# Two buffers of y with the bias added in place, a three-instruction scale and shift, and another order of steps on every engine of a graph-attention kernel

## The chip, the cores and the metric

The kernel runs on one core of one Trainium2 chip. The metric is the device time of one execution in microseconds (us), the median of three runs. Its engines are named as the profile names them: PE (TensorE matmul), PEld (its weight loads), DVE (VectorE), ACT (ScalarE), POOL (GpSimd) and SP (SyncE, which here only issues DMAs).

## The reference, cut to what matters

For 128 images of 128 tokens by 512 features, two layers follow each other, each with a residual and a layernorm:

```python
# layer 0, per image
alpha = (x @ wq0) @ (x @ wk0).T              # 128 x 128
alpha = softmax(relu(alpha) * (adj != 0), axis=1)
y = layernorm(x + alpha @ (x @ w0))
# layer 1, per image: 16 heads of 32
q, k, v = y @ Wq + bq, y @ Wk + bk, y @ Wv + bv
s = where(adj == 0, -inf, q @ k.T / sqrt(32))
out = layernorm(y + softmax(s) @ v @ Wo + bo)
```

Inputs and outputs are float32.

## The kernel before, in words

Every matrix product is made of three float16 products: each operand is written as a high part (HI) and the rest (LO), and PE adds high by high, high by low and low by high. Each result in PSUM is therefore read twice: ACT writes its HI part, then DVE writes LO as value minus HI.

The images go in 32 groups of four. A group passes through these steps, where the first number of a step is the slice of 128 output columns, the image of the group, or the softmax quad (0 to 15, four quads of heads for each of four images):

- layer 0: `t` (four jobs, x times the folded weight W_A), `alpha` (two), softmax (`alpha`, `p0r`, `p0` on ACT and DVE), `z` (four, x weighted with p0), `g` (four, times W_0). DVE's `g` adds x (L828, which also frees `x_sb`), then takes mean and variance with bn_stats (L831) and bn_aggr (L833) into `ln0`.
- POOL's `g` turns them into scale and shift (`scale_and_shift`, L891 to L896, four instructions on 128x1), ACT's `norm0` applies them in place in `y_sb` (L660), ACT's `y_parts` writes HI of y (L671), POOL's `y_parts` writes LO (L900), and SP's `yT` (L405) turns both parts by a DMA transpose.
- POOL's `residual1` (L916) writes y plus the bias bo into a second tensor, `yb`.
- layer 1: `q`, `k`, `v` (four jobs each on PE), `S` (scores of one image, four PSUM banks), `sm` (DVE, mask and maximum), `exp` (ACT, four heads), `rc` (DVE, reciprocal), `nm` (POOL, L904, multiplies by it), `P` (HI on ACT, L698; LO on DVE, L714), `pT` (DMA transpose on SP), `PV` (PE), `o` (ACT and DVE), `fin` (PE, times W_O; DVE adds `yb`, L869, then takes bn_stats and bn_aggr), `fin` on POOL (scale and shift), `norm1` (ACT, then SP's store).

PE's 24 jobs of 12 matmuls of 512 columns (`t`, `g`, `q`, `k`, `v`, `fin`) hold most of its time.

The order on each engine is a list written out by hand: PE_ORDER, ACT_ORDER, DVE_ORDER, POOL_ORDER, SP_ORDER. Its entries are (step, number, age): in round p the engine does that step for group p minus age. An engine runs its list strictly in order, and a step whose semaphore isn't there holds back all that is behind it. So while PE does `g` of group p, it also does `S` and `PV` of group p-1 and `fin` of group p-2 and p-1. The text calls p "this group".

What is shared, and so decides who waits:

- seven PSUM banks (`ring`) are handed out in PE's order, each job takes the bank of the job seven turns before, and PE waits until DVE has freed it (`f_free`; `sm_ready` for scores). `PV` has a bank of its own, whose four quads of an image are read by `o`.
- `x_sb` has one buffer: the load of image k of the next group waits for DVE's `g` of image k of this one.
- `p_p` and `pT` have four slots: `P` (HI) of quad n waits for the transpose of quad n-4, `pT` of quad n for `PV` of quad n-4. `z_sb` has two: DVE's `fin` waits for the store of the image two before.
- `yT` has one buffer: the first `yT` of a group waits until PE has done `v` of image 3 of the group before.
- PE's first `q` of a group waits for all four `yT`.

```python
                elif what == "yT":
                    sp.wait_ge(ylo_ready, image(g, k + 1))
                    ...
                    elif k == 0:
                        for reader, last in (("q", KT - 1), ("k", KT - 1), ("v", sizes[g - 1] - 1)):
                            sp.wait_ge(f_full, jobs_done(g - 1, reader, last))
```

Of the kernel before, what the change touches and what calls it, by code (L numbers as in the profile page):

```python
# [942 lines left out]
```

## Time and profile before

| | |
|---|---|
| runs timed | 2504.72, 2505.02, 2504.98 us; median 2504.98 |
| profiled execution, its own time | 2507.24 us |
| its span, first to last instruction | 2505.4 us |
| mean granted TensorE clock | 0.993 of full speed |
| busy: PE, DVE, ACT, POOL | 2429.6, 2090.5, 1963.7, 1269.8 us |
| DMA queue of the loads, stores and transposes | 59% of 16 engines' span |

Busy time is the time in which an engine has an instruction in flight. The span is cut by the 32 groups: from one group's first `g` on PE to the next it takes 75.76 us in the middle of the run. Idle time of an engine is put down to the instruction it stood before and to what that instruction waited for.

### The profile page before, as it was taken

The numbers are of one execution on the slowest core, as the hardware profiler recorded it, in microseconds if no ns is written. First come the engines' busy times: TensorE is split into PE (matmuls) and PEld (weight loads), VectorE is DVE, ScalarE is ACT, GpSimd is POOL, SyncE is SP. The second block draws the span as 40 slices with busy tenths as digits, with TensorE's granted clock in tenths as the row PEclk, the third lists the DMA queues.
The fourth block names the chain that finished last, engine by engine and source line by source line (L and its number), as shares of the span: only waits on it lengthen the run. The fifth ranks groups of instructions, "written<-read, shape, count | busy, mean of one in ns | idle before, by whom it ended". The sixth has DMA issues, their size and how long they took to land.

```text
span 2505.4 us, 70006 instructions
## 1 busy us (share of the span) xinstructions
PE 2429.6 (97%) x24648; PEld 1248.0 (50%) x24648; DVE 2090.5 (83%) x7508; ACT 1963.7 (78%) x6286; POOL 1269.8 (51%) x1800
## 2 busy tenths in 40 slices
...
GB/s 179 63 112 119 130 113 110 116 125 119 119 121 98 113 133 123 105 120 114 117 120 129 113 109 115 127 119 119 114 110 110 133 123 105 121 113 117 128 91 119
DMA packets 888046, 293.22 MB, mean 117 GB/s; under 512 B 834832, under 2 KB 851216, under 8 KB 887696
## 3 DMA queue, kind: packets, MB, share of 16 engines
...
## 4 chain that ended last, share of the span: by engine, by line
PE 65%; POOL 11%; DVE 8%; ACT 6%; issue 5%; DMA 4%; SPq 0%; ACTq 0%; POOLq 0%; DVEq 0%
PE ring L428 49%; PE ring L434 7%; POOL y_p L900 4%; DMA yT<-y_p 4%; PE ring L439 3%; PE pv_bank L580 3%; DVE sm L849 3%; ACT e L688 3%; POOL ln L894 2%; PE ring L566 2%; DVE ln L831 2%; DVE y_sb L828 2%; POOL yb L916 2%; POOL ln L896 1%; ACT y_sb L660 1%
## 5 line engine op out<-in xcount | busy, mean ns | idle before, releaser
L904 POOL TENSOR_TENSOR e<-e,einv 128x512 f32<-128x512 f32 x512 | 586.1, 1155 | 967.1 <-DVE einv L860 966.8
L688 ACT ACTIVATE e<-sm,nmax 128x128 f32<-128x128 f32 x2048 | 793.3, 393 | 7.5 <-DVE nmax L849 7.5
L849 DVE CUSTOM_DVE_ANT_0 sm<-ring,maskb 128x128 f32<-128x128 f32 x2048 | 461.2, 282 | 35.4 <-PE ring L566 35.3
L714 DVE SCALAR_TENSOR_TENSOR p_p<-e,p_p 128x512 f16<-128x512 f32 x512 | 447.1, 879 | 49.7 <-ACT p_p L698 47.9
L698 ACT ACTIVATE p_p<-e 128x512 f16<-128x512 f32 x512 | 316.2, 625 | 182.4 <-DMA pT<-p_p 139.7
L688 ACT ACTIVATION_READ_ACCUMULATOR e<-sm,nmax 128x1 f32 x2048 | 394.5, 193 | 0.0
L428 PE MATMUL ring<-yT,W_Q 128*128 128x512 f16 x1536 | 349.4, 381 | 30.8 <-DMA yT<-y_p 30.8
L428 PE MATMUL ring<-W_V,yT 128*128 128x512 f16 x1536 | 350.3, 381 | 6.3 <-DMA yT<-y_p 5.5
L428 PE MATMUL ring<-xT,W_A 128*128 128x512 f16 x1536 | 347.5, 379 | 0.7 <-DMA xT<-x_p 0.7
L428 PE MATMUL ring<-yT,W_K 128*128 128x512 f16 x1536 | 341.9, 379 | 0.0
L434 PE MATMUL ring<-W_O,oT 128*128 128x512 f16 x1024 | 247.2, 385 | 10.7 <-ACT oT L705 9.3
L428 PEld LDWEIGHTS ring<-yT,W_Q 128*128 128x128 f16 x1536 | 146.1, 98 | 217.0 <-issue 48.3
L434 PE MATMUL ring<-W,bT 128*128 128x512 f16 x1024 | 242.2, 379 | 0.0
L428 PEld LDWEIGHTS ring<-yT,W_K 128*128 128x128 f16 x1536 | 148.9, 98 | 184.9 <-issue 8.7
L428 PEld LDWEIGHTS ring<-W_V,yT 128*128 128x128 f16 x1536 | 148.0, 98 | 185.6 <-DMA yT<-y_p 13.0
L428 PEld LDWEIGHTS ring<-xT,W_A 128*128 128x128 f16 x1536 | 144.8, 98 | 175.0 <-DMA xT<-x_p 2.9
L660 ACT ACTIVATE y_sb<-y_sb,ln 128x512 f32<-128x512 f32 x128 | 104.5, 816 | 153.1 <-POOL ln L896 153.1
L837 DVE SCALAR_TENSOR_TENSOR qk<-ring,bqk,qk 128x512 f16<-128x512 f32 x256 | 181.7, 744 | 39.4 <-ACT qk L632 39.1
L916 POOL TENSOR_TENSOR yb<-y_sb,bo_all 128x512 f32<-128x512 f32 x128 | 177.8, 1389 | 52.2 <-DVE z_sb L869 52.2
L630 ACT ACTIVATE bT<-ring 128x512 f16<-128x512 f32 x256 | 151.8, 593 | 54.4 <-PE ring L428 45.5
L714 DVE SCALAR_TENSOR_TENSOR bT<-ring,bT 128x512 f16<-128x512 f32 x256 | 171.8, 687 | 13.9 <-ACT bT L630 13.9
L632 ACT ACTIVATE qk<-ring,bqk 128x512 f16<-128x512 f32 x256 | 167.1, 679 | 19.9 <-PE ring L428 16.1
...
## 6 DMA issues: line engine op xcount, KB each, us to landing
x_sb<-in_x SPq DMA_DIRECT2D x128, 256.0 KB, 2.6
out_x<-z_sb SPq DMA_DIRECT2D x128, 256.0 KB, 3.0
...
pT<-p_p SPq DMA_TRANSPOSE x512, 3.3
xT<-x_p SPq DMA_TRANSPOSE x128, 2.9
yT<-y_p SPq DMA_TRANSPOSE x128, 2.9
...
```

Source lines behind the costliest of these rows:

```text
L428: mm = pe.matmul(bank, left(a), right(b), start=(k == 0 and n == 0), stop=(k == of - 1 and n == 2))
L434: pe.matmul(bank, left(a), right(b), start=(k == 0 and n == 0), stop=False)
L630: i = act.activation(dst, src, ACT.Copy, scale=scale)
L632: i = act.activation(dst, src, ACT.Identity, bias=bias, scale=scale)
L660: act.activation(y_sb[:, k, :], y_sb[:, k, :], ACT.Identity, bias=ln0[:, k, 10:11], scale=ln0[:, k, 9:10]).then_inc(y_ready, 1)
L688: act.activation(e1[:, softmax(g, k) % E_BUFS, h, :], sm[:, softmax(g, k) % SM_BUFS, h, :], ACT.Exp, scale=-1.0, bias=nmax[:, softmax(g, k ...
L698: act.activation(p_p[:, softmax(g, k) % P_BUFS, HI, :], e1[:, softmax(g, k) % E_BUFS, :, :].rearrange("p h m -> p (h m)"), ACT.Copy, scale ...
L714: return dve.scalar_tensor_tensor(out=dst, in0=src, scalar=scale, in1=hi, op0=ALU.mult, op1=ALU.subtract)
L837: dve.scalar_tensor_tensor(out=qk[:, n, LO, k, 0:toks], in0=front_bank(g, what, k)[:, 0:toks], scalar=bqk[:, n, k:k + 1], in1=qk[:, n, HI, ...
L849: last = dve.tensor_tensor_reduce(out=sm[:, softmax(g, k) % SM_BUFS, h, :], in0=s_bank(g, n, quad)[:, h * P:(h + 1) * P], in1=maskb[:, n, ...
L904: pool.tensor_tensor(e1[:, n, :, :], e1[:, n, :, :], einv[:, n, :].unsqueeze(2).to_broadcast([P, 4, P]), ALU.mult).then_inc(e_normed, 1)
L916: pool.tensor_tensor(yb[:, k, :], y_sb[:, k, :], bo_all[:, :], ALU.add).then_inc(yb_ready, 1)
```

## The change: what it does

- `y_sb` gets two buffers, taken in turn by the groups, and `yb` is gone. `residual1` adds the bias in place in `y_sb`. It now waits for POOL's own `y_parts` of that image (the last reader of the plain y) in place of `norm0` and of `fin` of the group before. DVE's `g` no longer waits for `residual1` of the group before, but for `fin` two groups before. DVE's `fin` reads `y_sb`.
- `scale_and_shift` has three instructions: the product of the mean with -1 (L892) goes into the last one. It is used by POOL's `g` and `fin`, eight times a group. One constant and its memset go.
- All five orders are new. The work in them is the same.

```diff
 PE_ORDER = [
-    ("S", 0, 1), ("PV", 8, 2), ("PV", 9, 2), ("PV", 10, 2), ("PV", 11, 2), ("t", 1, 0), ("S", 1, 1), ("t", 2, 0),
-    ("t", 3, 0), ("fin", 2, 2), ("alpha", 0, 0), ("alpha", 1, 0), ("v", 1, 1), ("v", 2, 1), ("z", 0, 0), ("z", 1, 0),
-    ("z", 2, 0), ("z", 3, 0), ("PV", 12, 2), ("PV", 13, 2), ("PV", 14, 2), ("PV", 15, 2), ("S", 2, 1), ("g", 0, 0),
-    ("g", 1, 0), ("fin", 3, 2), ("g", 2, 0), ("g", 3, 0), ("v", 3, 1), ("PV", 0, 1), ("PV", 1, 1), ("PV", 2, 1),
-    ("PV", 3, 1), ("S", 3, 1), ("fin", 0, 1), ("v", 0, 0), ("q", 0, 0), ("k", 0, 0), ("k", 1, 0), ("k", 2, 0),
-    ("PV", 4, 1), ("PV", 5, 1), ("PV", 6, 1), ("PV", 7, 1), ("q", 1, 0), ("k", 3, 0), ("q", 2, 0), ("q", 3, 0),
-    ("fin", 1, 1), ("t", 0, -1),
+    ("q", 3, 1), ("k", 0, 1), ("k", 1, 1), ("k", 2, 1), ("k", 3, 1), ("fin", 1, 2), ("PV", 8, 2), ("PV", 9, 2),
+    ("PV", 10, 2), ("PV", 11, 2), ("S", 0, 1), ("t", 0, 0), ("t", 1, 0), ("S", 1, 1), ("t", 2, 0), ("t", 3, 0),
+    ("fin", 2, 2), ("alpha", 0, 0), ("alpha", 1, 0), ("v", 1, 1), ("v", 2, 1), ("z", 0, 0), ("z", 1, 0), ("z", 2, 0),
+    ("z", 3, 0), ("PV", 12, 2), ("PV", 13, 2), ("PV", 14, 2), ("PV", 15, 2), ("S", 2, 1), ("g", 0, 0), ("g", 1, 0),
+    ("g", 2, 0), ("fin", 3, 2), ("g", 3, 0), ("v", 3, 1), ("PV", 0, 1), ("PV", 1, 1), ("PV", 2, 1), ("PV", 3, 1),
+    ("S", 3, 1), ("fin", 0, 1), ("v", 0, 0), ("q", 0, 0), ("q", 1, 0), ("q", 2, 0), ("PV", 4, 1), ("PV", 5, 1),
+    ("PV", 6, 1), ("PV", 7, 1),
 ]
 ACT_ORDER = [
...
-    ("P", 1, 1), ("P", 2, 1), ("exp", 3, 1), ("alpha", 0, 0), ("alpha", 1, 0), ("p0", 0, 0), ("p0", 1, 0),
-    ("v", 1, 1), ("v", 2, 1), ("z", 0, 0), ("z", 1, 0), ("z", 2, 0), ("z", 3, 0), ("o", 3, 2), ("exp", 4, 1),
-    ("P", 3, 1), ("exp", 5, 1), ("exp", 6, 1), ("P", 4, 1), ("norm1", 2, 2), ("exp", 7, 1), ("norm0", 0, 0),
-    ("y_parts", 0, 0), ("P", 5, 1), ("norm0", 1, 0), ("y_parts", 1, 0), ("norm0", 2, 0), ("y_parts", 2, 0),
-    ("o", 0, 1), ("norm0", 3, 0), ("y_parts", 3, 0), ("v", 3, 1), ("exp", 8, 1), ("x_parts", 0, -1),
-    ("x_parts", 1, -1), ("P", 6, 1), ("P", 7, 1), ("exp", 9, 1), ("P", 8, 1),
+    ("q", 0, 1), ("exp", 11, 2), ("q", 1, 1), ("norm1", 3, 3), ("P", 9, 2), ("x_parts", 2, 0), ("exp", 12, 2),
+    ("P", 10, 2), ("o", 1, 2), ("P", 11, 2), ("exp", 13, 2), ("P", 12, 2), ("q", 2, 1), ("x_parts", 3, 0),
+    ("exp", 14, 2), ("k", 0, 1), ("q", 3, 1), ("k", 1, 1), ("P", 13, 2), ("exp", 15, 2), ("k", 2, 1), ("P", 14, 2),
+    ("norm1", 0, 2), ("P", 15, 2), ("k", 3, 1), ("o", 2, 2), ("exp", 0, 1), ("t", 0, 0), ("exp", 1, 1), ("exp", 2, 1),
+    ("t", 1, 0), ("t", 2, 0), ("exp", 3, 1), ("t", 3, 0), ("P", 0, 1), ("alpha", 0, 0), ("P", 1, 1), ("alpha", 1, 0),
+    ("norm1", 1, 2), ("v", 1, 1), ("p0", 0, 0), ("p0", 1, 0), ("exp", 4, 1), ("v", 2, 1), ("z", 0, 0), ("z", 1, 0),
+    ("z", 2, 0), ("z", 3, 0), ("P", 2, 1), ("o", 3, 2), ("P", 3, 1), ("exp", 5, 1), ("exp", 6, 1), ("norm0", 0, 0),
+    ("y_parts", 0, 0), ("x_parts", 0, -1), ("P", 4, 1), ("exp", 7, 1), ("norm0", 1, 0), ("y_parts", 1, 0),
+    ("P", 5, 1), ("norm0", 2, 0), ("y_parts", 2, 0), ("norm1", 2, 2), ("exp", 8, 1), ("o", 0, 1), ("norm0", 3, 0),
+    ("y_parts", 3, 0), ("v", 3, 1), ("P", 6, 1), ("exp", 9, 1), ("P", 7, 1), ("v", 0, 0), ("exp", 10, 1), ("P", 8, 1),
+    ("x_parts", 1, -1),
 ]
 DVE_ORDER = [
...
-    ("P", 0, 1), ("t", 2, 0), ("t", 3, 0), ("sm", 6, 1), ("fin", 2, 2), ("alpha", 0, 0), ("alpha", 1, 0),
-    ("sm", 7, 1), ("p0r", 0, 0), ("rc", 3, 1), ("p0r", 1, 0), ("p0", 0, 0), ("p0", 1, 0), ("P", 1, 1), ("v", 1, 1),
-    ("v", 2, 1), ("z", 0, 0), ("z", 1, 0), ("z", 2, 0), ("z", 3, 0), ("o", 3, 2), ("P", 2, 1), ("rc", 4, 1),
-    ("P", 3, 1), ("sm", 8, 1), ("rc", 5, 1), ("sm", 9, 1), ("g", 0, 0), ("g", 1, 0), ("sm", 10, 1), ("fin", 3, 2),
-    ("g", 2, 0), ("P", 4, 1), ("rc", 6, 1), ("rc", 7, 1), ("sm", 11, 1), ("g", 3, 0), ("o", 0, 1), ("P", 5, 1),
+    ("P", 14, 2), ("q", 3, 1), ("k", 2, 1), ("k", 3, 1), ("P", 15, 2), ("fin", 1, 2), ("sm", 0, 1), ("sm", 1, 1),
...
+    ("rc", 2, 1), ("P", 0, 1), ("alpha", 0, 0), ("alpha", 1, 0), ("p0r", 0, 0), ("rc", 3, 1), ("P", 1, 1),
+    ("p0r", 1, 0), ("v", 1, 1), ("p0", 0, 0), ("p0", 1, 0), ("fin", 2, 2), ("rc", 4, 1), ("v", 2, 1), ("z", 0, 0),
+    ("z", 1, 0), ("z", 2, 0), ("z", 3, 0), ("o", 3, 2), ("P", 2, 1), ("sm", 8, 1), ("rc", 5, 1), ("g", 0, 0),
+    ("P", 3, 1), ("g", 1, 0), ("sm", 9, 1), ("g", 2, 0), ("sm", 10, 1), ("P", 4, 1), ("rc", 6, 1), ("fin", 3, 2),
+    ("rc", 7, 1), ("g", 3, 0), ("P", 5, 1), ("sm", 11, 1), ("o", 0, 1), ("rc", 8, 1), ("P", 6, 1), ("v", 3, 1),
...
 POOL_ORDER = [
-    ("nm", 15, 2), ("fin", 1, 2), ("residual1", 1, 1), ("nm", 0, 1), ("nm", 1, 1), ("nm", 2, 1), ("nm", 3, 1),
-    ("fin", 2, 2), ("nm", 4, 1), ("residual1", 2, 1), ("nm", 5, 1), ("g", 0, 0), ("residual1", 3, 1), ("g", 1, 0),
-    ("y_parts", 0, 0), ("g", 2, 0), ("y_parts", 1, 0), ("g", 3, 0), ("y_parts", 2, 0), ("y_parts", 3, 0),
+    ("nm", 1, 1), ("fin", 1, 2), ("nm", 2, 1), ("nm", 3, 1), ("residual1", 1, 1), ("fin", 2, 2), ("nm", 4, 1),
+    ("g", 0, 0), ("nm", 5, 1), ("g", 1, 0), ("y_parts", 0, 0), ("g", 2, 0), ("nm", 6, 1), ("nm", 7, 1),
+    ("y_parts", 1, 0), ("g", 3, 0), ("y_parts", 2, 0), ("y_parts", 3, 0), ("fin", 3, 2), ("nm", 8, 1),
+    ("residual1", 2, 1), ("nm", 9, 1), ("nm", 10, 1), ("residual1", 3, 1), ("residual1", 0, 0), ("nm", 11, 1),
...
 SP_ORDER = [
-    ("pT", 12, 1), ("adj", 0, -2), ("pT", 13, 1), ("norm1", 0, 1), ("adjT", 0, -1), ("pT", 14, 1), ("pT", 15, 1),
-    ("pT", 0, 0), ("norm1", 1, 1), ("pT", 1, 0), ("pT", 2, 0), ("load", 0, -2), ("load", 1, -2), ("load", 2, -2),
-    ("pT", 3, 0), ("load", 3, -2), ("yT", 0, -1), ("yT", 1, -1), ("yT", 2, -1), ("yT", 3, -1), ("pT", 4, 0),
-    ("pT", 5, 0), ("pT", 6, 0), ("norm1", 2, 1), ("pT", 7, 0), ("pT", 8, 0), ("norm1", 3, 1), ("xT", 0, -2),
-    ("pT", 9, 0), ("xT", 1, -2), ("pT", 10, 0), ("xT", 2, -2), ("xT", 3, -2), ("pT", 11, 0),
+    ("xT", 2, -1), ("pT", 11, 1), ("xT", 3, -1), ("adjT", 0, -1), ("pT", 12, 1), ("pT", 13, 1), ("norm1", 0, 1),
+    ("pT", 14, 1), ("pT", 15, 1), ("load", 0, -2), ("pT", 0, 0), ("norm1", 1, 1), ("pT", 1, 0), ("load", 1, -2),
+    ("pT", 2, 0), ("pT", 3, 0), ("yT", 0, -1), ("yT", 1, -1), ("yT", 2, -1), ("yT", 3, -1), ("pT", 4, 0),
+    ("pT", 5, 0), ("adj", 0, -2), ("load", 2, -2), ("pT", 6, 0), ("pT", 7, 0), ("norm1", 2, 1), ("norm1", 3, 1),
+    ("load", 3, -2), ("pT", 8, 0), ("xT", 0, -2), ("pT", 9, 0), ("xT", 1, -2), ("pT", 10, 0),
 ]
@@ scale_and_shift (POOL), used for g and fin
                     pool.tensor_scalar(ln[:, 8:9], ln[:, 7:8], eps, shrink, ALU.add, ALU.mult).then_inc(moments, 1)
-                    pool.tensor_tensor(ln[:, 10:11], ln[:, 6:7], mone[:, :], ALU.mult).then_inc(moments, 1)
-                    pool.wait_ge(moments, 2 * value)
+                    pool.wait_ge(moments, value)
                     pool.tensor_tensor(ln[:, 9:10], ln[:, 8:9], mhalf[:, :], ALU.pow).then_inc(rstd, 1)
                     pool.wait_ge(rstd, value)
-                    pool.tensor_tensor(ln[:, 10:11], ln[:, 10:11], ln[:, 9:10], ALU.mult).then_inc(shift, 1)
+                    pool.tensor_scalar(ln[:, 10:11], ln[:, 6:7], -1.0, ln[:, 9:10], ALU.mult, ALU.mult).then_inc(shift, 1)
@@ DVE, step g
-                    if g:
-                        dve.wait_ge(yb_ready, image(g - 1, k + 1))
+                    if g > 1:
+                        dve.wait_ge(f_free, freed(g - 2, "fin", k))
@@ POOL, step residual1
-                    pool.wait_ge(y_ready, image(g, k + 1))
-                    if g:
-                        pool.wait_ge(f_free, freed(g - 1, "fin", k))
-                    else:
+                    pool.wait_ge(ylo_ready, image(g, k + 1))
+                    if g == 0:
                         pool.wait_ge(bo_ready, 1)
-                    pool.tensor_tensor(yb[:, k, :], y_sb[:, k, :], bo_all[:, :], ALU.add).then_inc(yb_ready, 1)
+                    pool.tensor_tensor(y_sb[:, g % 2, k, :], y_sb[:, g % 2, k, :], bo_all[:, :], ALU.add).then_inc(yb_ready, 1)
```

SP's list is one round behind the others: its `load` of age -2 is the next group's x, its `yT` of age -1 this group's, its `pT` of age 0 the group before.

## Rows read from the trace of the kernel before

**Rows 1.** The page's part 1: busy us, share, instructions.

```profile
PE 2429.6 (97%) x24648; PEld 1248.0 (50%) x24648; DVE 2090.5 (83%) x7508; ACT 1963.7 (78%) x6286; POOL 1269.8 (51%) x1800
```

**Rows 2.** Waits of PE from 84 to 2420 us: total us, times, longest.

```profile
PE ring L428 <- DMA yT<-y_p: 30.4, 32, 2.1
PE ring L434 <- ACT oT L705: 6.1, 28, 1.1
```

**Rows 3.** PE in order of time, one round: start, duration, [idle before].

```profile
1256.40 1.90 PE L434 MATMUL ring<-W,bT 128*128 128x512 f16 x8
...
1266.77 1.89 PE L434 MATMUL ring<-W,bT 128*128 128x512 f16 x8
...
1272.04 0.85 PE L580 MATMUL pv_bank<-pT,v_p 128*32 128x128 f16 x48
1273.85 1.90 PE L434 MATMUL ring<-W_O,oT 128*128 128x512 f16 x8 [0.17 <-ACT oT L705]
...
1280.11 2.75 PE L428 MATMUL ring<-yT,W_Q 128*128 128x512 f16 x12 [0.91 <-DMA yT<-y_p]
...
1327.82 2.84 PE L428 MATMUL ring<-p,x_p 128*128 128x128 f16 x48
...
1332.16 1.90 PE L434 MATMUL ring<-W,bT 128*128 128x512 f16 x8
```

**Rows 4.** The chain of work into that `q`: start, us, what.

```profile
1266.20 1.27 POOL yb L916
...
1274.39 0.83 ACT y_sb L660
...
1275.95 1.17 POOL y_p L900
...
1277.14 2.73 DMA yT<-y_p
```

**Rows 5.** DVE in order of time, same round.

```profile
1261.42 0.68 DVE L828 SCALAR_TENSOR_TENSOR y_sb<-ring,x_sb 128x512 f32<-128x512 f32 x1
...
1262.87 0.18 DVE L833 BATCH_NORM_AGGREGATE ln<-ln 128x2 f32<-128x6 f32 x1
...
1265.37 0.69 DVE L869 SCALAR_TENSOR_TENSOR z_sb<-ring,yb 128x512 f32<-128x512 f32 x1
...
1274.43 1.58 DVE L714 SCALAR_TENSOR_TENSOR p_p<-e,p_p 128x512 f16<-128x512 f32 x1
...
1326.22 1.24 DVE L714 SCALAR_TENSOR_TENSOR p<-e,st,p 128x128 f16<-128x128 f32 x4
```

**Rows 6.** POOL in order of time, same round.

```profile
1270.70 0.19 POOL L892 TENSOR_TENSOR ln<-ln,mone 128x1 f32<-128x1 f32 x1
1270.97 0.55 POOL L894 TENSOR_TENSOR ln<-ln,mhalf 128x1 f32<-128x1 f32 x1
...
1274.31 1.16 POOL L900 TENSOR_TENSOR y_p<-y_sb,y_p 128x512 f16<-128x512 f32 x1
```

**Rows 7.** ACT: `o`, and one quad of `exp`, its first and last instruction.

```profile
1273.21 0.58 ACT L705 ACTIVATE oT<-pv_bank 128x512 f16<-128x512 f32 x1
...
1276.26 0.39 ACT L688 ACTIVATE e<-sm,nmax 128x128 f32<-128x128 f32 x1
...
1277.70 0.19 ACT L688 ACTIVATION_READ_ACCUMULATOR e<-sm,nmax 128x1 f32 x1
```

**Rows 8.** SP's queue in order of time, merged by line.

```profile
1262.13 5.89 SPq L387 DMA_DIRECT2D x_sb<-in_x  x3
...
1272.20 6.16 SPq L405 DMA_TRANSPOSE yT<-y_p  x4
```

**Rows 9.** PE: first wait of the loop, and the longest inside it.

```profile
65.82 5.30 PE L428 MATMUL ring<-W_V,yT 128*128 128x512 f16 x12 [4.84 <-DMA yT<-y_p]
...
747.29 4.44 PE L428 MATMUL ring<-yT,W_Q 128*128 128x512 f16 x12 [2.09 <-DMA yT<-y_p]
```

**Rows 10.** Busy time by stretch: PE, PEld, DVE, ACT, POOL; clock.

```profile
2420.00:2505.00 85.00, 64.59 (x744) 29.77 (x744) 65.33 (x257) 65.93 (x237) 44.20 (x64) 0.88 0.62 119
```

More of the change, by code:

```diff
@@ L42 @@
 PE_ORDER = [
[7 rows of a table removed]
[7 rows of a table added]
 ]
 ACT_ORDER = [
[11 rows of a table removed]
[7 rows of a table added]
+    ("y_parts", 0, 0), ("x_parts", 0, -1), ("P", 4, 1), ("exp", 7, 1), ("norm0", 1, 0), ("y_parts", 1, 0),
+    ("P", 5, 1), ("norm0", 2, 0), ("y_parts", 2, 0), ("norm1", 2, 2), ("exp", 8, 1), ("o", 0, 1), ("norm0", 3, 0),
+    ("y_parts", 3, 0), ("v", 3, 1), ("P", 6, 1), ("exp", 9, 1), ("P", 7, 1), ("v", 0, 0), ("exp", 10, 1), ("P", 8, 1),
+    ("x_parts", 1, -1),
 ]
 DVE_ORDER = [
[13 rows of a table removed]
[13 rows of a table added]
 ]
 POOL_ORDER = [
-    ("nm", 15, 2), ("fin", 1, 2), ("residual1", 1, 1), ("nm", 0, 1), ("nm", 1, 1), ("nm", 2, 1), ("nm", 3, 1),
-    ("fin", 2, 2), ("nm", 4, 1), ("residual1", 2, 1), ("nm", 5, 1), ("g", 0, 0), ("residual1", 3, 1), ("g", 1, 0),
-    ("y_parts", 0, 0), ("g", 2, 0), ("y_parts", 1, 0), ("g", 3, 0), ("y_parts", 2, 0), ("y_parts", 3, 0),
-    ("nm", 6, 1), ("nm", 7, 1), ("nm", 8, 1), ("fin", 3, 2), ("nm", 9, 1), ("nm", 10, 1), ("nm", 11, 1),
-    ("nm", 12, 1), ("nm", 13, 1), ("nm", 14, 1), ("fin", 0, 1), ("residual1", 0, 0),
+    ("nm", 1, 1), ("fin", 1, 2), ("nm", 2, 1), ("nm", 3, 1), ("residual1", 1, 1), ("fin", 2, 2), ("nm", 4, 1),
+    ("g", 0, 0), ("nm", 5, 1), ("g", 1, 0), ("y_parts", 0, 0), ("g", 2, 0), ("nm", 6, 1), ("nm", 7, 1),
+    ("y_parts", 1, 0), ("g", 3, 0), ("y_parts", 2, 0), ("y_parts", 3, 0), ("fin", 3, 2), ("nm", 8, 1),
+    ("residual1", 2, 1), ("nm", 9, 1), ("nm", 10, 1), ("residual1", 3, 1), ("residual1", 0, 0), ("nm", 11, 1),
+    ("nm", 12, 1), ("nm", 13, 1), ("fin", 0, 1), ("nm", 14, 1), ("nm", 15, 1), ("nm", 0, 0),
 ]
 SP_ORDER = [
[5 rows of a table removed]
[5 rows of a table added]
 ]
@@ L190, in graph_layers @@
         mhalf = sb("mhalf", [P, 1])
-        mone = sb("mone", [P, 1])
         x_sb = sb("x_sb", [P, X_BUFS, GB, D])
@@ L206, in graph_layers @@
         st0 = sb("st0", [P, 5, GB])
-        y_sb = sb("y_sb", [P, GB, D])
+        y_sb = sb("y_sb", [P, 2, GB, D])
         ln0 = sb("ln0", [P, GB, 11])
@@ L214, in graph_layers @@
         v_p = sb("v_p", [P, 2, GB, D], F16)
-        yb = sb("yb", [P, GB, D])
         sm = sb("sm", [P, SM_BUFS, 4, P])
@@ L332, in raw @@
             return words.bitcast(F32).rearrange("p (t o) -> p t o", t=KT)
-        raw_q0 = y_sb[:, :, :]
-        raw_k0 = yb[:, :, :]
+        raw_q0 = y_sb[:, 0, :, :]
+        raw_k0 = y_sb[:, 1, :, :]
         raw_w = [raw(y_p[:, :, :, :].rearrange("p a b c -> p (a b c)")), raw(v_p[:, :, :, :].rearrange("p a b c -> p (a b c)")),
@@ L659, in step @@
                     act.wait_ge(shift0, image(g, k + 1))
-                    act.activation(y_sb[:, k, :], y_sb[:, k, :], ACT.Identity, bias=ln0[:, k, 10:11],
+                    act.activation(y_sb[:, g % 2, k, :], y_sb[:, g % 2, k, :], ACT.Identity, bias=ln0[:, k, 10:11],
                                    scale=ln0[:, k, 9:10]).then_inc(y_ready, 1)
@@ L670, in step @@
                         act.wait_ge(w_split, W0_READY)
-                    act.activation(y_p[:, k, HI, :], y_sb[:, k, :], ACT.Copy).then_inc(yhi_ready, 1)
+                    act.activation(y_p[:, k, HI, :], y_sb[:, g % 2, k, :], ACT.Copy).then_inc(yhi_ready, 1)
                 elif what in ("q", "k"):
@@ L825, in step @@
                     dve.wait_ge(f_full, jobs_done(g, what, k))
-                    if g:
-                        dve.wait_ge(yb_ready, image(g - 1, k + 1))
-                    dve.scalar_tensor_tensor(out=y_sb[:, k, :], in0=front_bank(g, what, k)[:, :], scalar=1.0 / PROJ,
+                    if g > 1:
+                        dve.wait_ge(f_free, freed(g - 2, "fin", k))
+                    dve.scalar_tensor_tensor(out=y_sb[:, g % 2, k, :], in0=front_bank(g, what, k)[:, :], scalar=1.0 / PROJ,
                                              in1=x_sb[:, g % X_BUFS, k, :], op0=ALU.mult, op1=ALU.add).then_inc(f_free, 1)
                     dve.wait_ge(f_free, freed(g, what, k))
-                    dve.bn_stats(ln0[:, k, 0:6], y_sb[:, k, :]).then_inc(bn0, 1)
+                    dve.bn_stats(ln0[:, k, 0:6], y_sb[:, g % 2, k, :]).then_inc(bn0, 1)
                     dve.wait_ge(bn0, image(g, k + 1))
```

7 lines of the change are left out of this document (3 added, 4 removed), and 20 rows, old and new, of tables (ACT_ORDER, DVE_ORDER).

## The prediction, as put on record

> **What bounds the kernel now.** I read the page's busy shares first: PE has an instruction in flight for 97% of the span, the others for 83% or less [rows 1]. So the time is PE's work plus PE's waits, and the question is how much waiting is left and who ends it. The waits of PE over the 31 rounds between the start (before 84 us) and the last group (after 2420 us) answer that: 30.4 us before the first `q` of a group for the transposed y, 6.1 us before a `fin` for ACT's `o`, and little else [rows 2]. PE in order of time shows what a round is: from one first `g` (1256.40) to the next (1332.16) 75.76 us, of which 0.91 + 0.17 us are idle, so 74.68 us are a floor that no order of these jobs gets under [rows 3]. The most that the change can take from the loop is therefore about 37 us, 1.5%; a new wait has no such ceiling.
>
> I set a clock to T = 0 at the first `g` (1256.40). The chain of work into the late `q` runs: POOL's `residual1` of the group before (T 9.8, 1.27 us), then POOL's scale and shift and `y_parts` in turn, ACT's `norm0` of image 3 (T 17.99), POOL's last `y_parts` (T 19.55), its transpose (T 20.74, 2.73 us), `q` at T 23.71 [rows 3, 4]. PE was free for it at 22.80, and at 22.63 without the 0.17 us before `fin`. From the start of that `norm0` to `q` it is 5.72 us, whatever comes before.
>
> **The change, part by part.**
>
> *Scale and shift in three instructions.* From the start of L892 to the next is 0.27 us [rows 6]; a step takes 1.36 us now and 1.09 us then, eight times a group. POOL is busy for half the span [rows 1], so only the four of `g` on the chain can count: at most 4 x 0.27 = 1.1 us a round if nothing else stood in it, zero if ACT sets the time. The last one changes its form from two tensors to a scalar and a tensor on 128x1; between zero and the 0.55 us of the power next to it [rows 6] I take no change, since it is the same handful of elements.
>
> *`residual1` out of the chain.* It waited for DVE's `fin` of image 3, which DVE began at 1265.37 [rows 5], and stood ahead of `g` of image 1: 1.27 us plus its wait. In the new list no `residual1` stands between `g` and the last `y_parts`; three stand after them, where POOL has time, one ahead of `fin` of image 2.
>
> *DVE's `g` earlier.* DVE began its first `g` at T 5.0 although PE ended that job near 2.8 (a job is 10.37 / 4 = 2.59 us from start to start, [rows 3]), since `P`, `sm` 8 and `sm` 9 stood ahead. Now only `sm` 8 and a reciprocal do. They wait for `exp` 5, which I put at T 1.1 to 2.7 (a quad of `exp` is 1.6 us, [rows 7]). So DVE starts `g` at 2.9, hands over at 4.5 (1.63 us, [rows 5]), and POOL gives the shift at 5.6.
>
> *What is put into the chain in return.* On ACT, `x_parts`, `P` 4, `exp` 7, `norm1` and `exp` 8 now stand between the first `norm0` and `o`. From 5.6 on ACT does three `norm0` (0.83 each, [rows 4]), `norm1` (as long), three `y_parts`, `x_parts` and two `P` (0.6 each, after `o`'s 0.58 for a pass of that size, [rows 7]) and two `exp`: 3.3 + 3.6 + 3.2 = 10.1 us, so it is at `o` at T 15.7. `o` itself waits for `PV` 3: 1272.04 + 0.85, T 16.5 [rows 3]. Margin 0.8 us. `norm0` of image 3 follows at 17.05; in the kernel before, `o` ran at 16.8 to 17.4 and `norm0` at 17.99 [rows 4, 7].
> On POOL, `nm` 6 and 7 (some 1.1 us each) stand ahead of `y_parts` 1. `nm` 7 waits for DVE's `rc` 7 behind `fin`: about T 12.5. Then `nm` to 13.6, `y_parts` 1 to 14.8 (1.16, [rows 6]), `g` of image 3 to 15.9 and `y_parts` 2 to 17.1. So the shift is there 1.1 us ahead of its `norm0`, and POOL is free 1.5 us ahead of the last `y_parts` at 18.6.
> On SP, the four transposes can't begin until PE has done `v` of image 3, and they did so at 1272.20, T 15.8; the fourth can't start before about 19.7, at 1.3 us an issue [rows 8]. The chain gives 17.05 + 2.75 = 19.8. Both agree, so no speed-up of ACT or POOL gives more than this: `q` at 17.05 + 5.72 = 22.77. PE is free at 22.63, as `o` no longer holds `fin` back. **That is a wait of 0.14 us a round in place of 1.18** ((30.4 + 6.1) / 31 on average).
>
> *SP's loads.* `load` 0 now stands ahead of `pT` 0, and `load` 1 ahead of `pT` 2, and wait for DVE's `g` at T 3.6 and 6.1. Behind them are `pT` 0 to 3, wanted by `PV` at 15.6; at 1.3 us an issue they are out by T 10. Costed at nothing, cover 2 us; without DVE's earlier `g` (T 5.0) half of it is gone. In return `yT` no longer stands behind loads 2 and 3, which come behind `pT` 5 and put off `pT` 7, issued near T 25.7. Landed at 29, it is wanted at 31.
>
> *PE's order.* `q` 0, 1, 2, `PV` 4 to 7, `q` 3, the four `k`, `fin`, `PV` 8 to 11, `S` 0 in place of `q`, three `k`, `PV`, `q`, `k`, two `q`, `fin`, `t`, `S` 0. No work goes. Two covers get shorter. `PV` 4 to 7 come one job earlier (2.6 us; the 2 us left are in the line above). `S` 0 wants LO of `k` 3, and between lie one `fin` and four `PV` (3.4 us) where `fin` and `t` lay (5.2 us). ACT and DVE need 1.4 us for that `k` if they are free; along ACT's list, which is nearly full from T 23 on (six `exp`, nine `P`, eight `q` and `k`), I find it done at 46.3 against 47.9. Nothing, cover 1.6 us.
>
> *The softmax of layer 0.* ACT now does a `P`, a `norm1` and a `v` ahead of `p0`, 1.9 us more. PE's `z` of image 3 needs the last `p0` 0.5 us after `z` starts at 1327.82. DVE had its four LO parts done at 1327.46 [rows 3, 5], 0.9 us early. Along the new lists, DVE no longer does `fin` first and starts `alpha` 0.4 us earlier, and I find the last LO part 4.3 us ahead of the next `g`, which is 1327.86: 0.5 us early. Cost nothing, with the thinnest cover of all.
>
> *POOL against DVE.* A `P` of DVE took 1.58 us from 1274.43 on, while POOL's `y_parts` ran until 1275.47 [rows 5, 6]: DVE got nowhere until POOL was done. The new list lets `residual1` of image 1 run about 5.4 to 6.8 us before the next `g`, just ahead of the four `p0` (from 5.5 us before). A collision of some tenths there eats the 0.5 us. I take 0.2 us a round for such things and for late DMAs (the longest wait of the loop was 2.1 us), 6 us in all; bounds 0 and 0.8 (1.27 less 0.5) a round.
> The Trainium skill ("SBUF — State Buffer", section "SBUF: two separate sides") says that the pair of ports which VectorE and GpSimd share is an exclusive lock, held for a whole instruction, and that a VectorE instruction with two SBUF inputs takes it. By that rule, which the 1.58 us bear out, `residual1` would block a `p0` that meets it for up to its full length, the third rival below.
>
> *Start and end.* At the start `yT` 0 waited behind four loads, and PE 4.84 us for it [rows 9]; now behind two, so `v` can start near 62.9 in place of 65.8, but `q` then waits for `yT` 3 near 69.5 where it started at 70.9. Against that stands the first `S` 0, now without cover (1.4 us). Net 0, give or take 2. One late transpose cost 2.09 us and then a `q` of 4.44 in place of 2.75 us [rows 3, 9]: 1.7 us, gone if the wait shrinks; I count 1. In the last 85 us PE is busy for 65 and ACT for 66 [rows 10], the chain of softmaxes sets the end, and the new lists have the same steps there: 0, give or take 3.
>
> **Sum.** Profiled execution 2507.2; less 36.5 (waits of the loop), plus 31 x 0.14 = 4.3, plus 6, less 1: 2480.0. The median of the runs lies 2.3 us under the profiled execution: **2478 us**, -1.1%. Its own range: from 2467 (no collisions, a good start) to 2490.
>
> **Rivals.**
> 1. *ACT takes the place of POOL (no or half a gain).* The five steps put ahead of `norm0` 3 make it late, if ACT reaches `o` after 16.5. The margin is 0.8 us; each tenth beyond is a tenth a round. At 1.8 us late it is no change; half of it, 2491 (2490 to 2500). For: the steps put in are 5.2 us of work (`x_parts`, `P`, `norm1`, two `exp`), more than the 2.1 us by which DVE's `g` comes earlier. Against: before, ACT stood idle in that stretch for POOL's shifts; what it fills is partly that.
> 2. *Slower: the end of `q`/`k`.* ACT hands over `q` 2 some 6 us after PE and is behind all through T 23 to 46. If `k` 3 is later than the 1.6 us of cover, `S` 0, and then everything, slips: it decides from 2.8 us on, when the new wait eats the 1.2 us saved. At 3.5 us late the round is 0.7 us longer: 2505 + 22 = 2527.
> 3. *The ports at `p0`.* 0.8 us a round on top: 2478 + 25 - 6 = 2497, a gain of 0.3%.
> 4. *The edits do nothing by themselves:* if the old order of steps set the chain, new lists alone would give the same 2478; the same time, another reason.
>
> **How the numbers follow.** A measurement of this kernel tells 0.2% (5 us) from no change. Nearly hidden (with rival 4) 0.60, 2467 to 2490; rival 1 0.17; rival 3 0.08; slower by rival 2 or a stall of that kind 0.15. Rivals 1 and 3 end below 2500 in most cases. Faster 0.79, within 0.2% 0.07, slower 0.14. The range leaves out the slower cases and the best 3%: 2465 to 2503.
>
> **What would show it.** In the trace after: a round of 74.8 to 75.1 us on PE; waits for yT of 3 to 8 us in place of 30.4 in the loop, none for `o`; DVE's first `g` at T 2.9; `norm0` of image 3 right behind `o`, its idle time ended by ACT's own queue and no longer by POOL; SP's fourth `yT` at T 19.8. Wrong if a wait of PE appears before `S`, `z` or `PV` 4 to 7, or if `norm0` 3 starts after T 17.5.

## The result, and the profile after

The changed kernel takes 2511.1 us (median of 10 runs, 2508.3 to 2513.5), the kernel before 2504.5 us (10 runs, 2503.0 to 2505.0). The ratio is 1.0026, with a 95% interval of 1.0018 to 1.0034: slightly slower, where 2478 us and 1.1% less were forecast. The kernel after missed the forecast by 33 us.

First the page's busy shares and its row of SP's DMA queue (packets, MB, share of 16 engines' span), of the kernel after; they answer to [rows 1].

```profile
PE 2423.9 (97%) x24648; PEld 1249.2 (50%) x24648; DVE 2074.5 (83%) x7508; ACT 1928.3 (77%) x6286; POOL 1219.2 (49%) x1543
...
q1 hardware_dynamic: 887696, 288.75, 60.8%
```

POOL has 257 instructions and 51 us less, as meant. PE is still busy for 97%. The queue carries the same packets and bytes as before, but its share of the engines' time was 59.1% before. That is the first hint: the same transfers take longer.

The waits of PE over the same stretch (84 to 2420 us) of the kernel after, total us, times, longest, against [rows 2]:

```profile
PE ring L426 <- DMA yT<-y_p: 42.0, 45, 3.1
PE ring L564 <- DVE qk L835: 1.6, 1, 1.6
PE ring L564 <- DVE nmax L847: 0.9, 1, 0.9
PE ring L432 <- ACT bT L628: 0.7, 1, 0.7
PE ring L432 <- ACT oT L703: 0.3, 1, 0.3
PE pv_bank L578 <- DMA pT<-p_p: 0.2, 1, 0.2
```

The 6.1 us for ACT's `o` are gone, as forecast. The 30.4 us for yT, forecast at 4.3, have become 42.0, and there are 45 of them in 31 rounds, so that some rounds wait twice. Now the steps of one round, which has its first `g` on PE at 1566.66 (that is T = 0). PE, ACT and POOL, in order of time, against [rows 3, 6, 7]:

```profile
1582.30 0.85 PE L578 MATMUL pv_bank<-pT,v_p 128*32 128x128 f16 x48
1583.11 0.85 PE L564 MATMUL ring<-qk 32*128 32x128 f16 x48
1583.89 1.90 PE L432 MATMUL ring<-W_O,oT 128*128 128x512 f16 x8
1585.63 1.03 PE L437 MATMUL ring<-W_O,oT 128*128 128x512 f16 x4
1587.43 2.76 PE L426 MATMUL ring<-W_V,yT 128*128 128x512 f16 x12 [0.78 <-DMA yT<-y_p]
1590.35 6.85 PE L426 MATMUL ring<-yT,W_Q 128*128 128x512 f16 x31 [0.15 <-issue]
```

```profile
1583.20 0.60 ACT L703 ACTIVATE oT<-pv_bank 128x512 f16<-128x512 f32 x1 [0.90 <-PE pv_bank L578]
1583.70 0.80 ACT L658 ACTIVATE y_sb<-y_sb,ln 128x512 f32<-128x512 f32 x1
```

```profile
1585.24 1.16 POOL L896 TENSOR_TENSOR y_p<-y_sb,y_p 128x512 f16<-128x512 f32 x1 [0.85 <-ACT y_p L669]
```

DVE's first `g` (not shown) starts at 1569.46, T 2.8. `o` runs at T 16.5, `norm0` of image 3 right behind it at T 17.04, POOL's last `y_parts` at T 18.58, and POOL then stands idle for it, not the other way round. But PE already waits ahead of `v` of image 0, at T 20, for the first yT, and `q` starts at T 23.7. The chain of waits names it (start, duration, what):

```profile
1579.78 2.60 PE ring L426 x12
1582.47 4.91 DMA yT<-y_p
1587.43 2.76 PE ring L426 x12
```

PE's `v` of image 3 frees the buffer, the transpose starts at once, as it should, and then takes 4.91 us in place of the 2.73 us that the sum had for one [rows 4]. No compute engine stands in this piece of the chain. The page's medians over all 128 transposes say it is no single case: 3.7 us from issue to landing, 2.9 before.

Two things can be told apart in the moved bytes. In a round in which nothing else comes between the transposes, the rate itself is lower. Here are DMA's busy tenths and GB/s in 40 slices of 0.2 us, and the summary, over 8 us: the kernel before from 1348 us, where its first yT is issued, then the kernel after from 590 us, where its first yT is issued at 591.65.

```profile
DMA  9998409999802999950000699991004999930799
GB/s 307 459 338 328 164 20 242 287 294 289 177 1 51 278 288 288 292 115 0 0 0 0 156 289 291 291 258 27 0 0 105 284 291 292 279 61 0 152 216 214
...
yT<-y_p SPq DMA_TRANSPOSE x4, 2.7
```

```profile
DMA  0000002000000069999987999996999999689999
GB/s 0 0 0 0 0 0 82 0 0 0 0 0 0 0 124 220 211 210 205 172 168 141 212 209 216 205 182 135 187 227 210 207 198 183 112 152 228 209 207 209
...
yT<-y_p SPq DMA_TRANSPOSE x4, 3.3
```

Within a block a yT transpose moved some 290 GB/s before and 205 to 220 GB/s after; from issue to landing that is 2.7 and 3.3 us. (The single 82 in the second view is a packet of 16 KB that was over before the transposes began to move data.) The second thing is a hole. In the round of the chain above, 3 us from 1584.5 on in slices of 0.075 us, kernel after:

```profile
DMA  9999985689999999999000101000001002999999
GB/s 181 205 191 147 205 165 93 113 174 222 451 222 208 195 137 119 58 27 17 0 0 0 7 7 10 10 7 10 10 7 14 10 7 41 266 283 304 276 294 264
...
q8 instruction: 1, 0.02, 1.8%
```

For 1.1 us almost nothing moves, and exactly there one packet of another queue lies, 16 KB of instructions. The page counts 196 of them in the run. As they come one per 256 instructions of PE, and a round has 1565 (its weight loads, matmuls and semaphore waits, counted in the compiled program), there are 6.1 in each round, and their place in it drifts. A later pair of runs bears the count out: 7,398 more instructions (77,019 in place of 69,621, in e8 below) bring 29 more packets, 225 in place of 196.

### The profile page after: what moved, and what is told of

It reads as the page before. It is cut to its first block, busy times and chain, and to the rows that moved or that the text cites. A ratio compares the mean times of both kernels' runs of the same rounds, so it can differ in the third digit from the quotient of the medians.

```text
span 2509.3 us, 69621 instructions
## 1 busy us (share of the span) xinstructions
PE 2423.9 (97%) x24648; PEld 1249.2 (50%) x24648; DVE 2074.5 (83%) x7508; ACT 1928.3 (77%) x6286; POOL 1219.2 (49%) x1543
## 3 DMA queue, kind: packets, MB, share of 16 engines
q8 instruction: 196, 3.21, 0.5%
## 4 chain that ended last, share of the span: by engine, by line
PE 85%; DMA 5%; ACT 4%; POOL 2%; issue 1%; DVE 1%; SPq 1%; POOLq 0%; ACTq 0%
PE ring L426 53%; PE ring L432 17%; PE ring L437 8%; DMA yT<-y_p 4%; PE pv_bank L578 4%; PE ring L564 3%; POOL y_p L896 2%; ACT e L686 1%; ACT y_sb L658 1%; DMA pT<-p_p 1%; ACT y_p L669 1%; SPq L403 1%; PE ring L452 1%; ACT p_p L696 0%; POOL e L900 0%
## 5 line engine op out<-in xcount | busy, mean ns | idle before, releaser
L900 POOL TENSOR_TENSOR e<-e,einv 128x512 f32<-128x512 f32 x512 | 571.7, 1122 | 890.9 <-DVE einv L858 889.0
L712 DVE SCALAR_TENSOR_TENSOR p_p<-e,p_p 128x512 f16<-128x512 f32 x512 | 398.9, 779 | 128.2 <-ACT p_p L696 128.1
L686 ACT ACTIVATION_READ_ACCUMULATOR e<-sm,nmax 128x1 f32 x2048 | 389.4, 190 | 0.0
L426 PE MATMUL ring<-xT,W_A 128*128 128x512 f16 x1536 | 342.4, 379 | 0.0
L426 PE MATMUL ring<-yT,W_K 128*128 128x512 f16 x1536 | 336.7, 379 | 0.0
L888 POOL TENSOR_SCALAR ln<-ln 128x1 f32<-128x1 f32 x256 | 80.3, 314 | 321.2 <-DVE ln L831 218.9
L628 ACT ACTIVATE bT<-ring 128x512 f16<-128x512 f32 x256 | 144.4, 590 | 77.6 <-PE ring L426 76.0
L910 POOL TENSOR_TENSOR y_sb<-y_sb,bo_all 128x512 f32<-128x512 f32 x128 | 198.3, 1559 | 0.0
```

Source lines behind the costliest of these rows:

```text
L426: mm = pe.matmul(bank, left(a), right(b), start=(k == 0 and n == 0), stop=(k == of - 1 and n == 2))
L628: i = act.activation(dst, src, ACT.Copy, scale=scale)
L686: act.activation(e1[:, softmax(g, k) % E_BUFS, h, :], sm[:, softmax(g, k) % SM_BUFS, h, :], ACT.Exp, scale=-1.0, bias=nmax[:, softmax(g, k ...
L712: return dve.scalar_tensor_tensor(out=dst, in0=src, scalar=scale, in1=hi, op0=ALU.mult, op1=ALU.subtract)
L900: pool.tensor_tensor(e1[:, n, :, :], e1[:, n, :, :], einv[:, n, :].unsqueeze(2).to_broadcast([P, 4, P]), ALU.mult).then_inc(e_normed, 1)
L910: pool.tensor_tensor(y_sb[:, g % 2, k, :], y_sb[:, g % 2, k, :], bo_all[:, :], ALU.add).then_inc(yb_ready, 1)
```

## The experiments

Each kernel was timed in 5 rounds; "before" is the kernel before on the same chip, and each ratio is against that. The sets ran on different chips, where the kernel before took 2502.1 to 2503.7 us; differences between runs of different sets are given as they stand, and hold within some 3 us.

**First set: the address.** The edit removes `mone`, 4 bytes a partition. Tensors are placed one behind the other, each at a multiple of 32, so that everything behind it moves down by 32 bytes:

```
            before    after
x_p, start   80640    80608     (a multiple of 256; 32 off a multiple of 64)
y_p          88832    88800
xT           97024    96992
yT          105216   105184
p_p, start  193888   193856     (96 past a multiple of 256; 64 past)
```

*e1_after_pad*: after, with the old addresses.

```diff
         mhalf = sb("mhalf", [P, 1])
+        pad = sb("pad", [P, 8])
```

> The changed kernel with one unused tensor of 32 bytes per partition where the constant of -1 had been, so that x_sb, adj, x_p, y_p, xT and yT lie where they lay in the kernel before (yT at byte 105216 of each partition, a multiple of 64; in the changed kernel at 105184, which is not). Nothing else differs. Theory A (the address slows the transposes of x and y): the fourth transpose of y lands in 2.8 us again in place of 3.4, the waits of PE for yT in the loop fall from 42 us to 5 to 20, the time to 2478 to 2492 us. Theory B (the new order of SP's list packs transfers together, and so each takes longer): no change, 2511 us and 42 us of waits.

Measured: 2494.2 us (2488.3 to 2496.2), before 2503.7; ratio 0.9958 (0.9945 to 0.9970). Eight unused numbers a partition take 17 us off the kernel after. That is 2 us short of Theory A's 2478 to 2492, and the waits for yT, expected at 5 to 20 us, are still 28.1:

```profile
PE ring L427 <- DMA yT<-y_p: 28.1, 41, 2.1
PE ring L565 <- DVE qk L836: 1.8, 2, 1.6
```

*e2_before_shift*: the kernel before, with nothing but the addresses of after.

```diff
-        mone = sb("mone", [P, 1])
...
+        mone = sb("mone", [P, 1])     # as the last tensor
```

> The kernel before, with the constant of -1 allocated behind all other tensors: x_sb to p0 move down by 32 bytes, to the addresses of the changed kernel. No instruction changes. Theory A: transposes of y land 0.5 us later, 15 us more waiting in the loop, 2515 to 2525 us. Theory B: 2505 us, as before.

Measured: 2522.6 us (2519.0 to 2527.3); ratio 1.0072 (1.0060 to 1.0085), 19 us slower. Same instructions, same orders:

```profile
PE ring L428 <- DMA yT<-y_p: 41.8, 43, 2.0
PE ring L434 <- ACT oT L705: 5.5, 27, 1.1
```

The 41.8 us are those of the kernel after. So the address makes this difference, in both directions, and with the old buffers and orders too.

*e3_after_aligned* and *e4_before_aligned*: the small tensors go last and a pad of 384 bytes first, so that all the big ones start at multiples of 512.

```diff
+        pad = sb("pad", [P, 96])
...
-        mhalf = sb("mhalf", [P, 1])   # and bqk, bvc, st0, ln0, keys, nmax, esum, einv
...
+        mhalf = sb("mhalf", [P, 1])   # all of them, as the last tensors
```

> The changed kernel with all large tensors at multiples of 512 bytes and the small ones behind them, so that p_p, pT, y_sb and z_sb are aligned too (they lie at 64 or 96 past a multiple of 256 in both kernels). Theory A: as the first run or better by what the softmax transposes gain, 2470 to 2490 us. Theory B: 2511 us.

> The kernel before with the same layout at multiples of 512 bytes. Theory A: yT and xT were aligned already, so the last transpose of y gains little and POOL's chain still sets its wait: 2495 to 2505 us. Theory B: 2505 us.

Measured: 2492.1 us, 0.9951 (0.9939 to 0.9964), and 2502.4 us, 0.9992 (0.9983 to 1.0001). The queue's share falls to 56.9% and 55.9%, and pT lands earlier in e4 too (a median of 2.8 us in place of 3.3), but that was hidden: e4 can't be told from the kernel before, and e3, just outside its 2470 to 2490, gains no more than e1 did. What counts is yT.

The Trainium skill ("DMA: Bandwidth & Descriptors", section "How a descriptor splits into AXI transactions") says that a descriptor that doesn't start at a multiple of 256 bytes is fetched from the boundary below, so that unused bytes cost time. The trace agrees in direction: its packets here are of 256 bytes, y_p starts 224 past such a boundary after the change, and the rate fell from 290 to 210 GB/s. An estimate from the beats that this page of the Trainium skill counts (15 in place of 8) would give half the rate; measured is 0.72 of it. Nor does it matter here how far off the boundary a start is: the shortest landing is 3.02 us for pT from 96 past it (before), 3.02 from 64 past it (after) and 3.05 for yT from 224 past it (after), against 2.70 or 2.71 on it (pT in e4, yT before). So being at a multiple of 64 was not enough. That reading rather than writing is what costs was not tried apart, since y_p and yT always moved together.

**Second set: which part of the change does what.** All at the addresses of before.

*e5_before_three*: before, with the three-instruction scale and shift (`mone` stays allocated). *e6_old_orders*: e1 with the five orders of the kernel before. *e7_after_four*: after, with `mone` and the four instructions back.

```diff
+                    pool.tensor_scalar(ln[:, 10:11], ln[:, 6:7], -1.0, ln[:, 9:10], ALU.mult, ALU.mult).then_inc(shift, 1)   # e5: in; e7: out
```

> The kernel before with the three-instruction scale and shift alone; the constant of -1 stays allocated, so no address moves, and all orders stay. Theory A (POOL's chain of scale and shift, four times 0.27 us, sets the wait for y): ACT's norm0 of image 3 starts up to 0.8 us earlier in a round, the waits for yT and o in the loop (36.5 us) fall to 10 to 25 us, the time to 2484 to 2496 us. Theory B (what counts is residual1 and DVE's late g, that is, the order): 2500 to 2504 us.

> The changed kernel with its addresses restored, and all five orders of the kernel before: two buffers of y, bias in place, three instructions. Theory A: as the run with the three instructions alone, 2484 to 2496 us, and so as the changed kernel with its addresses restored (2494 us): the new orders bring nothing. Theory B: the orders bring the gain, so this lies near 2500 us.

> The changed kernel with four instructions in scale and shift again; the constant is back in its place, so the addresses are those of the kernel before. In the new order POOL has the shift of image 3 ready some 1 us before ACT wants it, so the 0.27 us of each step should lie in POOL's slack: 2493 to 2498 us against 2494. If POOL still sets the chain: 2505 us or more.

Measured: e5 2499.9 us, 0.9989 (0.9981 to 0.9998); e6 2490.6 us (2490.1 to 2494.4), 0.9957 (0.9944 to 0.9969); e7 2492.8 us, 0.9965 (0.9951 to 0.9979). The one instruction less brings 0.1% (e5, at most 0.2%), so Theory A, with 2484 to 2496 us for e5, was wrong about it. In the old orders the two buffers with the sum in place bring another 0.3% (e6 against e5), and the new orders on top bring nothing that can be measured: e6 and e1 are the same within their intervals. Waits of PE in e6, where `o` is waited for no longer either:

```profile
PE ring L427 <- DMA yT<-y_p: 28.0, 40, 2.8
PE pv_bank L579 <- DMA pT<-p_p: 1.4, 3, 0.6
```

The new orders with the old single buffer were not tried.

**Third set: the fetch.** Even at good addresses 28 us of waits for yT are left where 4.3 were forecast. In e1 the four yT of a group take 6.8 us from first issue to last landing in the 6 rounds in which no packet of instructions starts among them, and 7.7 us (median) in the other 25. The rest of the traffic could differ too, so I fixed the place of the fetches: waits on a semaphore that has long been reached, spread over a round of PE (`t`, `k`, `q`, `v`, `S`), add 227 instructions and make it 1792 = 7 x 256, and the packets fall at the same place of every round. `OFFSET` waits ahead of the first step of the loop choose the place; two of them go into one instruction, as e9 with 70 waits less has 35 instructions less (76,984). The two kernels differ in that one number.

```diff
+FILL_T, FILL_K, FILL_Q, FILL_V = 11, 11, 10, 11
+FILL_S = 6
+OFFSET = 266        # e9: 196
...
+            def fill(n):
+                for _ in range(n):
+                    pe.wait_ge(consts_ready, 1)
```

> The changed kernel with its addresses restored and 227 more waits of PE a round, each on a semaphore that is long there, in t, k, q of slice 3, v of images 1 and 2 and S: 1792 PE instructions a round in place of 1565, seven times 256, so that PE's instruction fetch (one transfer of 16 KB per 256 instructions) comes at the same places of every round. 266 waits ahead of the loop put it just before the first transpose of y and just after the last. Theory A (the fetch, when it falls among the transposes of y, stops them for some 1.6 us and gives back what the change gained): the four transposes take 6.8 us in nearly every round, waits for yT in the loop fall from 28 us to under 10, the time to 2475 to 2485 us (if the added waits cost PE nothing). Theory B (the fetch is a bystander): as the next run, 2494 us or more.

> The same kernel as the run before with 196 in place of 266 waits ahead of the loop, so that each round's fetch falls just behind the first transpose of y. Theory A: every round is hit, the four transposes take 7.7 us or more, waits for yT of 30 to 45 us in the loop, 2498 to 2510 us. Theory B: the same time as the run before within 2 us.

Measured: e8 2483.9 us (2482.2 to 2485.2), 0.9928 (0.9915 to 0.9942); e9 2506.7 us (2503.2 to 2510.2), 1.0018 (1.0009 to 1.0027). 23 us lie between two kernels with the same instructions but for those 70 waits. GB/s in slices of 0.2 us, 8 us from the first yT on (e8 from 1269.5, e9 from 1279.5), and the packets of the queue:

```profile
GB/s 0 0 0 0 0 0 0 87 284 288 291 288 74 0 154 289 288 291 260 30 5 192 288 292 292 231 12 27 250 288 293 294 158 1 64 220 214 201 216 188
...
yT<-y_p SPq DMA_TRANSPOSE x4, 2.8
```

```profile
GB/s 0 0 0 0 0 82 56 265 268 55 0 0 8 9 10 9 236 291 266 274 283 268 244 83 111 274 287 291 284 65 1 156 293 293 289 263 16 13 178 215
...
q8 instruction: 1, 0.02, 1.0%
...
yT<-y_p SPq DMA_TRANSPOSE x4, 3.4
```

e8 shows four blocks, one for each transpose, one after the other. In e9 the first breaks off, and for 1.2 us no more than 10 GB/s move; over the rounds from the third group on, the first yT lands 0.8 to 2.1 us later than e8's 2.72. In e8 the four take 6.8 to 7.0 us in all but the first two groups; PE's waits for yT fall to

```profile
PE ring L435 <- DMA yT<-y_p: 9.7, 31, 1.0
```

and stay at 28.6 us in e9, a little under the 30 to 45 expected.

The waits that I put in are not free, and they hide half of what the fetch costs. Here are PE's first `t` and SP's four yT of the third and of the last group, first in e1, then in e8:

```profile
26.94 10.52 PE L427 MATMUL ring<-xT,W_A 128*128 128x512 f16 x48
...
210.25 5.61 SPq L404 DMA_TRANSPOSE yT<-y_p  x4
...
2402.92 6.21 SPq L404 DMA_TRANSPOSE yT<-y_p  x4
```

```profile
34.66 12.88 PE L435 MATMUL ring<-xT,W_A 128*128 128x512 f16 x48 [6.91 <-issue]
...
221.38 5.29 SPq L407 DMA_TRANSPOSE yT<-y_p  x4
...
2394.00 5.30 SPq L407 DMA_TRANSPOSE yT<-y_p  x4
```

All 6.9 us of idle time with nothing to wait for stand at the very start, where the 266 waits come, and the fillers in the first `t` take 2.4 us more. So e8 reaches its third group 11 us late. From there to the last group it needs 2172.6 us against e1's 2192.7: in the 29 rounds between, the fetch costs e1 20 us, not the 10 between the two times. That fits the transposes themselves: over the last 30 groups the four yT of e1 take 22 us more in all than at 6.8 us each.

**Fourth set: do the two causes add.** The same filler in e3's layout, in the kernel before, and in the kernel after as it is.

> Kernel after with all the big tensors at multiples of 512 bytes (as in the third run) and TensorE's instruction fetches kept clear of the four yT transposes (as in the eighth). If the two causes are separate things, the third run's gain over the first (2494.2 - 2492.1 = 2 us) stands beside the eighth's gain over the first (2494.2 - 2483.9 = 10 us): 2482 us, the four yT in 6.8 us in nearly every round, PE's waits for yT in the loop at 8 to 10 us. If the aligned p_p and pT only made room that the fetches took, nothing is left to gain: 2484 us.

> Kernel before, unchanged but for the same 227 extra waits of PE in a round that keep the fetches clear of the four yT. My theory says that before is bound there by GpSimd, whose steps space the four transposes (7.67 us for the four without a fetch, 7.76 with one), so that it hides the fetch and gains little: 2498 to 2502 us (at most 0.1 us a round), and the yT waits stay near 28 us. The rival, that a fetch costs every kernel the same 10 us, gives 2494 us or less.

> Kernel after itself, with its addresses 32 bytes off, but the fetches kept clear. If the address and the fetch add, this is after less the 10 us of the fetch, 2511 - 10 = 2501 us, and each yT still takes 3.2 to 3.4 us, the four 7.37 us. If the loss of after was the fetch alone (the address only moved it among the transposes), this comes out like the eighth run, 2484 us. If it was the address alone, 2508 to 2511 us.

Measured: e10 2483.8 us (2482.5 to 2485.1), 0.9924 (0.9910 to 0.9938); e12 2502.4 us (2499.0 to 2505.1), 0.9997 (0.9988 to 1.0006); e11 2524.9 us (2522.9 to 2525.9), 1.0088 (1.0075 to 1.0102).

e12 against e8 is the address by itself, with no fetch in the way: 18.5 us. The four yT take 7.43 us in place of 6.8, and 31 x 0.6 is 19 us. Waits of PE in e12, and GB/s from 1276.5 on in the slices of e8's row:

```profile
PE ring L434 <- DMA yT<-y_p: 28.9, 31, 1.4
```

```profile
GB/s 0 0 0 0 0 0 0 23 196 215 224 200 197 184 112 196 220 207 200 212 171 123 207 218 207 205 201 173 100 206 211 210 214 202 162 133 218 219 202 218
```

The gaps between the four have closed, so there is no slack left in which a longer transpose could hide. And after against e12 (2511.1 to 2502.4) is the fetch at the bad addresses: 9 us, again with the costly start in e12. The loop by itself, from the first yT of the third group to that of the last:

| | third group | last group | between |
|---|---|---|---|
| after | 211.04 | 2417.45 | 2206.4 |
| e12, after with the fetch kept clear | 220.51 | 2409.70 | 2189.2 |
| e1, after with the old addresses | 210.25 | 2402.92 | 2192.7 |
| e8, old addresses and the fetch kept clear | 221.38 | 2394.00 | 2172.6 |
| before | 207.53 | 2412.58 | 2205.1 |
| e11, before with the fetch kept clear | 214.84 | 2429.82 | 2215.0 |

In one profiled execution of each, the fetch costs 17 and 20 us, the address 14 and 17, and both together 34. So they add, near enough. e10 ties with e8; of its two forecasts, 2482 if aligning the other tensors brings its 2 us and 2484 if it brings nothing, the second fits, though 2 us are too few to tell. These two are the fastest versions found, 18 to 19 us under the kernel before. What they would take without the 10 us at the start was not run.

e11 missed its 2498 to 2502 us by 23. Two of its waits and PE in order of time:

```profile
PE ring L436 <- DMA yT<-y_p: 16.2, 30, 0.7
PE pv_bank L589 <- DMA pT<-p_p: 13.7, 30, 1.2
PE ring L436 <- issue: 8.9, 30, 0.3
```

```profile
1283.96 0.69 PE L589 MATMUL pv_bank<-pT,v_p 128*32 128x128 f16 x36
1285.35 0.35 PE L589 MATMUL pv_bank<-pT,v_p 128*32 128x128 f16 x12 [0.71 <-DMA pT<-p_p]
...
1291.99 2.75 PE L436 MATMUL ring<-yT,W_Q 128*128 128x512 f16 x12 [0.22 <-DMA yT<-y_p]
1295.05 8.10 PE L436 MATMUL ring<-yT,W_K 128*128 128x512 f16 x36 [0.31 <-issue]
```

From `PV` 0 to `q` are 8.03 us, and 8.07 us in the kernel before (1272.04 to 1280.11, [rows 3]): taking the fetch out of the transposes did not bring `q` forward there, since the four still span 7.64 us (7.67 to 7.76 before). That much of the theory holds: GpSimd's steps space them. But the wait only moved to pT (13.7 us), where the packet now falls, and behind a stalled `q` the fillers of `k` hold PE up for 0.3 us. Of the 22 us, 17 lie between the two profiled executions: 7 in the start and 10 in the loop (table). As a measure of the fetch in the kernel before this run is spoilt by its own filler. The trace of the kernel before gives a better one: over its last 30 groups the four yT take 5.5 us more in all than at the 7.66 of a round without a fetch, where e1 had 22 and after has 20 (over 7.4).

## Why the prediction was wrong, point by point

- **The step that failed: "The chain gives 17.05 + 2.75 = 19.8. Both agree ... `q` at 17.05 + 5.72 = 22.77."** In the 5.72 us the transpose stood as a constant of 2.73 us, taken from one round, and so did SP's part of 1.3 us an issue. In the kernel after the first transpose of a group took 3.2 us undisturbed (the later ones up to 3.6) and up to 5.0 us when a fetch met it, and `q` came at T 23.7. So the term of the sum that failed is 31 x 0.14 = 4.3 us of waits for yT: it measured 42.0.
- **The address** was not in the sum at all: the removal of `mone` was costed as one instruction less. It cost 17 us (after against e1), 19 (e2 against before) and 18.5 (e12 against e8). As e2 shows, it costs the kernel before as much, so this part has nothing to do with the slack that the change took out.
- **The fetch** was mostly hidden in the kernel before, as the last yT started late for POOL's sake and a fetch mostly hit the first. There it lengthened the four transposes by 5.5 us in all; in the changed kernel, which has less slack between them, by 20 to 22. The prediction had for such things "0.2 us a round ... for late DMAs", 6 us. It costs 17 to 20 us, and 23 lie between e8's place and e9's (28 in the loop, 2172.6 and 2200.9).
- **The two together are the miss.** 2478, less the 6 allowed for late DMAs, plus 17 (address) plus 20 (fetch) is 2509, beside 2511.1 measured. With both gone, the rounds are as forecast: 74.84 us in e8 (median from first yT to first yT), where 74.8 to 75.1 were forecast, SP's fourth yT 3.98 us behind the first, at T 19.8; PE's waits for yT are then 9.7 us, not 4.3. e8's own 2484 still holds the 10 us of its start.
- **The engines' steps held**: `g` on DVE at T 2.8 (2.9), `norm0` of image 3 at 17.04 (17.05), the last `y_parts` at 18.58 (18.6), `o` waited for 0.3 us in all.
- **Start and end**, both put at 0: with good addresses (e1) the third group's first yT comes 2.7 us later than before and the run ends 3.0 us sooner after the last group's, so that they cancel by luck.
- **Covers**: `z` waits for nothing. `S` waits twice, for 1.6 and 0.9 us, before 136 us, and `PV` once for 0.2 us. Rivals 1 to 3 (ACT, the end of `k`, the ports at `p0`) did not come about. The slower side came true by a mechanism that none of them had.
- **Rival 4 is turned round.** It said that the new orders might be all of the gain. At equal addresses they are none of it that can be measured (e1 against e6, both with drifting fetches): the edits bring 0.4% with the old orders, of which the three instructions are 0.1%. DVE's earlier `g` moved a step that ended up with idle time behind it, since SP's four transposes can't start before PE's `v` of image 3.
